# Batch 0's first steps by halves of its tokens, a weight load issued ahead of the first save, and another order of the stacking transfers

## Chip, cores and metric

One core of a Trainium2 chip runs the whole kernel. The metric is the device time of one execution in microseconds; lower is better. Inputs and outputs lie in the chip's main memory (HBM).

## What is computed

Eight batches (`B = 8`) of 256 tokens with 256 features pass two layers, all in float32. Cut to what matters:

```python
# layer 0: an adapter whose weights are generated for each batch
dWd = ((h_lang @ Wdd.T + bdd) * 0.1).reshape(B, BN, D)      # BN = 128, D = 256
dWu = ((h_lang @ Wdu.T + bdu) * 0.1).reshape(B, D, BN)
down = relu(einsum('bld,bnd->bln', x, Wd + dWd) + bd)
x = x + einsum('bln,bdn->bld', down, Wu + dWu) + bu
# layer 1: a transformer block, modulated by a condition of each batch
g1, b1, g2, b2, a1, a2 = split(cond, 6)
h = layernorm(x) * g1 + b1
q, k, v = split(h @ W_qkv.T + b_qkv, 3)                     # 16 heads of 16
o = softmax(q k^T / 4) v @ W_o.T + b_o
x = x + o * a1
h = layernorm(x) * g2 + b2
x = x + (gelu(h @ W_f1.T + b_f1) @ W_f2.T + b_f2) * a2
```

## The kernel before

Each engine has its own program, written out by hand; they meet only at semaphores. A product that must keep float32's accuracy is made of three TensorE matmuls of a high and a low part (`three`, L952).

**Weights of layer 0** (to about 50 us). The generator matrices stream in as 16 chunks of 1 MB through a ring of nine slots. TensorE multiplies each chunk as it lands (`delta_chunk`, L1254; `delta_done` counts them), ScalarE copies, TensorE transposes and VectorE adds. The ring's slots are used again later: slot 6 holds the float32 copy of `W_f1` (`wf1_f`) and after it `gelu_f`, slots 0 to 3 hold `q_stack` and `k_stack`.

**The fronts** (to about 116 us): for batch after batch `down` (L967), ScalarE's `relu` (L475), `up` (L976), VectorE's sum `x1_sum` (L729), the statistics (L704, L708, L711), GpSimd's reciprocal root (`rstd`, L366), VectorE's `norm1` (L716), the transposes of the normalised tile (L983; batch 0's at L990), the modulated copies `h1T_hi`, `h1T_f`, `h1T_lo`, and the projections q, k and v. ScalarE and VectorE cut q and k into high and low parts in `qk_parts` (`q_high`, `k_high`, L496; `q_low`, `k_low`, L722). There are two such buffers, so `q_high(b)` of batch 2 and later first waits until the save of batch b-2 has landed (`qk_saved`). Batch 0 differs: its projections have their own functions, and `modulation(0, 4)` (L831, VectorE), which waits for TensorE's `columns(4, ...)` (L1278), stands ahead of its `norm1`.

In the fronts ScalarE also turns `wf1_f` into its high part by quarters (`weights_high`, L531). The first quarter stands right after `k_high(2)` and ahead of `copy_v(2)` (L523) and `relu(5)`. From batch 2 on, pairs of heads of batch 0's attention maxima are woven in (`early_max`: TensorE `max_pair` L1110, VectorE `row_max` L776). The first pair waits for all twelve stacking transfers of batch 0.

**Main loop** (from about 116 us to the end): in round i the scores, exponentials and values of batch i, the maxima of batch i+1, and the MLP of batches i-1 and i-2.

**SyncE's queue** issues every DMA in one order, and a wait there holds all that stands behind it. `save(b)` (L254) writes q and k of a batch to a scratch in HBM, 1 MB. `stack(b, w, dst)` (L262) reads it back into `q_stack` (w = 0) or `k_stack` (w = 1), where three 16-row parts lie under one another, once at partitions 0 to 47 (r = 0) and once at 64 to 111 (r = 1): six DMAs of 16 partitions and 128 KB each. Around the change the queue reads:

```python
            sp.dma_start(wo_f[:, :], wo_in).then_inc(ld_wo, 16)

            save(0)
            sp.wait_ge(ones_set, 2)
            sp.wait_ge(qk_saved[0], 16)
            stack(0, 0, q_stack)
            stack(0, 1, k_stack)
            sp.dma_start(wf1_f[:, :], wf1_in).then_inc(ld_wf1, 16)
            sp.wait_ge(down_done, 4)
            sp.dma_start(wf2_f[:, :], wf2_in).then_inc(ld_wf2, 16)
            save(1)
            save(2)
            sp.wait_ge(dve_cond, 4)
            sp.dma_start(a_scr, a_sb[:, :]).then_inc(a_saved, 16)
            sp.wait_ge(qk_saved[1], 16)
```

After it come `stack(1)`, `save(3)`, `save(4)`, the rows `a12`, `stack_negmax(0)` and `save(5)`.

Of the kernel before, what the change touches and what calls it, by code (L numbers as in the profile page):

```python
# [6 lines left out]
ALU = mybir.AluOpType  # L7
# [5 lines left out]
D = 256  # L13
# [28 lines left out]
NCHUNK = 16  # L42
# [15 lines left out]
M_BANKS = (3, 4, 5)  # L58
# [5 lines left out]
def build(nc, x_tok, x_feat, cols_in, hbd_in, ident_in, base_in, small_w, wc_in, wqkv_in, wf1_in, wdelta_in,  # L64
          wf2_in, wo_in, rows_in, bcrow_in, out):
    ctx = ExitStack()
    with ctx:
# [6 lines left out]
        def sem(name):  # L74
            return ctx.enter_context(nc.semaphore(name))
# [102 lines left out]
            "ld_a12_", "qk_saved", "stacked")]  # L178
        qk_late_saved = sem("qk_late_saved")
        half_hi, half_whole = map(sem, ("half_hi", "half_whole"))  # L180
        ld_last = [sem(f"ld_last{k}") for k in range(KH)]
        ld_ring = [sem(f"ld_ring{i}") for i in range(RING)]
        (delta_done, delta_copied, deltaT_done, delta_ready) = map(sem, (
# [49 lines left out]
        def _(sp):  # L233
# [22 lines left out]
                  .then_inc(qk_late_saved if b >= FRONTS else qk_saved[b % 2], 16)  # L256

            def stack(b, w, dst):
                for r in range(RT):
                    for n, part in enumerate(STACK_PARTS[w]):  # L260
                        row = r * ROWS + n * DH
                        sp.dma_start(dst[b % 2][row:row + DH].rearrange("d e g n -> d e (g n)").bitcast(FP32),  # L262
                                     qk_scr[b, :, r, :, w, part].rearrange("e d n -> d e n")).then_inc(stacked[b % 2], 16)
# [47 lines left out]
            load_x(3, 4, 8)  # L311
            sp.dma_start(rows[:, 1:3], rows_in[:, 1:3]).then_inc(ld_rows, 16)
            sp.dma_start(wo_f[:, :], wo_in).then_inc(ld_wo, 16)

            save(0)
            sp.wait_ge(ones_set, 2)
            sp.wait_ge(qk_saved[0], 16)
            stack(0, 0, q_stack)
            stack(0, 1, k_stack)
            sp.dma_start(wf1_f[:, :], wf1_in).then_inc(ld_wf1, 16)  # L320
            sp.wait_ge(down_done, 4)
            sp.dma_start(wf2_f[:, :], wf2_in).then_inc(ld_wf2, 16)
            save(1)
# [373 lines left out]
        def _(dve):  # L697
# [28 lines left out]
            def x1_sum(b):  # L726
                dve.wait_ge(up_done, b + 1)
                dve.wait_ge(xb_ready, b + 1)
                dve.tensor_tensor(X[:, b], bank2(B_UP), X[:, b], ALU.add).then_inc(x1_ready, 1)  # L729

            def stats1(b):
                stats(b, X[:, b], x1_ready, bn1, bns1_ready, mv1, st1_ready, ve1, ve1_ready)

            def norm1(b):
                if b >= 2:
                    dve.wait_ge(h1tr_done, b - 1)
                normalise(b, h1[b % 2], X[:, b], mv1, rs1, rs1_ready, h1_ready)
# [109 lines left out]
                add_delta(n)  # L847
            add_delta_half(0)
            add_delta_half(1)
            x1_sum(0)  # L850
            stats1(0)
            dve.wait_ge(pe_cond, 3)
            modulation(0, 4)
            norm1(0)
            dve.wait_ge(h1tr_done, 1)
            whole_of(h1T_f, (B_H1, M_BANKS[1]), 0, M_G1, M_B1, 1).then_inc(h1T_f_ready, 1)
            dve.wait_ge(h1T_f_ready, 1)
# [88 lines left out]
        def _(pe):  # L946
# [14 lines left out]
            def down(b):  # L961
                half, at_ = b // (B // 2), b % (B // 2)
                pe.wait_ge(ld_xT[x_group(b)], 16)
                if b >= 1:
                    pe.wait_ge(relu_ready, b)
                for k in range(KT):
                    m = pe.matmul(PS[:, B_DN, 0:P], w_ad[:, b, k * 128:(k + 1) * 128], xT[half][:, at_, k, :],  # L967
                                  start=k == 0, stop=k == KT - 1)
                m.then_inc(down_done, 1)

            def up(b):
                pe.wait_ge(relu_ready, b + 1)
                if b >= 1:
                    pe.wait_ge(x1_ready, b)
                for t in range(TT):
                    m = pe.matmul(PS[:, B_UP, t * D:(t + 1) * D], downT[b % 2][:, t * 128:(t + 1) * 128],  # L976
                                  w_ad[:, b, D:2 * D], start=True, stop=True)
                m.then_inc(up_done, 1)

            def transpose4(out_, x):  # L980
# [6 lines left out]
            def transpose_apart(banks, x):  # L987
                for f in range(KT):
                    for t in range(TT):
                        m = pe.transpose(PS[:, banks[f], t * 128:(t + 1) * 128], x[:, t, f * 128:(f + 1) * 128], ident[:, :])  # L990
                return m

            def early_max(b, place_):
                if b == 2 and place_ == 2:
                    pe.wait_ge(dve_cond, 4)
                if place_ in EARLY_MAX.get(b, ()):
                    max_pair(0, EARLY_MAX[b][place_], M_BANKS[:2])

            def h1_transpose(b):
                pe.wait_ge(h1_ready, b + 1)  # L1000
                if b == 0:
                    transpose_apart((B_H1, M_BANKS[1]), h1[0]).then_inc(h1tr_done, 1)
                    return
                if b == B - 1:
                    pe.wait_ge(h1T_f_ready, b)
                    pe.wait_ge(relu_ready, B)
                    transpose_apart((B_H1, B_DN), h1[1]).then_inc(h1tr_done, 1)
                    return
                pe.wait_ge(h1T_f_ready, b)
                transpose4(bank(B_H1), h1[b % 2]).then_inc(h1tr_done, 1)  # L1010
# [299 lines left out]
            down(0)  # L1310
            pe.wait_ge(delta_ready, NCHUNK // 2 + 1)
            up(0)
            pe.wait_ge(act_cond, 2)
            pe.wait_ge(ld_wc1, 16)
            columns(4, range(4), wc, s2).then_inc(pe_cond, 1)
            down(1)
            h1_transpose(0)
            down(2)
            up(1)
            project_q_first()  # L1320
            project_k_first()
            project_v_first()
# [183 lines left out]
```

## Time and profile before

| | |
|---|---|
| median of 3 runs | 343.6 us (342.95 to 343.76) |
| the profiled execution: its own time | 343.82 us |
| its span, first to last instruction | 342.0 us |
| TensorE busy | 310.3 us (91%) |
| VectorE busy, ScalarE busy | 208.5 us (61%), 207.2 us (61%) |
| GpSimd busy | 106.2 us (31%) |
| DMA queue of the loads and stores | 52.47 MB, 54.9% of 16 engines' span |
| mean granted TensorE clock | 0.985 |

Times in the trace count from the span's start. A busy share is a mean over stages with different limits, so it does not say what a change in one stage is worth. An idle time in brackets stands ahead of an instruction and names what ended it. PE is TensorE, DVE VectorE, ACT ScalarE, POOL GpSimd, SP SyncE. A granted clock of 1.00 is 2.4 GHz, 0.50 is 1.2 GHz. For a DMA, the time from issue to landing takes in what is ahead of it in the queue.

### The profile page before, as it was taken

Reading aid. Unit: us, or ns where it says so; the run is one execution under the profiler, and the core shown is the slowest. Engines: PE = TensorE matmul, PEld = TensorE weight load, DVE = VectorE, ACT = ScalarE, POOL = GpSimd, SP = SyncE. Lnnn points to the kernel's source line nnn. Section 1 sums busy time; section 2 is a strip of 40 time slices with the busy share of each in tenths; the row PEclk is TensorE's granted clock in tenths of the full one; section 3 lists DMA queues with packets and bytes.
Section 4 is the critical chain, followed back from the end, with each engine's and each line's share of the span. In section 5 each row is a group of like instructions: output and inputs, shape, how many; then the busy total and the mean of one; then the engine's idle time right before and its main releaser. Section 6 shows DMA issues by size and latency. Waiting matters only on the chain.

```text
span 342.0 us, 6716 instructions
## 1 busy us (share of the span) xinstructions
PE 310.3 (91%) x2644; PEld 240.3 (70%) x2644; DVE 208.5 (61%) x418; ACT 207.2 (61%) x416; POOL 106.2 (31%) x98
## 2 busy tenths in 40 slices
PE   0698788999699999999999999999999999999996
PEld 0223227977487867868978977977977977967895
DVE  0022225776379786787687686696787777721843
ACT  0314014554376695667777777786886886886661
POOL 4000054654233191290232223223233143143220
PEclk9999998999699999999999999999999999999999
DMA  7999999779897606926516616617607501001010
GB/s 259 424 421 423 421 385 412 310 117 225 353 153 243 209 0 96 230 115 102 82 63 96 92 61 97 93 39 120 94 22 135 94 8 57 2 10 56 1 33 31
DMA packets 18623, 52.89 MB, mean 155 GB/s; under 512 B 2960, under 2 KB 5648, under 8 KB 15136
## 3 DMA queue, kind: packets, MB, share of 16 engines
q1 hardware_dynamic: 18592, 52.47, 54.9%
q8 instruction: 21, 0.34, 0.5%
q14 instruction: 10, 0.08, 0.1%
HBM read 41.82 MB, written 10.50 MB: 153 GB/s over the span
## 4 chain that ended last, share of the span: by engine, by line
PE 71%; DMA 12%; ACT 6%; DVE 6%; SPq 2%; issue 2%; POOL 0%; ACTq 0%; DVEq 0%
PE PS L952 35%; PE PS L1152 9%; PE PS L1134 7%; PE PS L1110 5%; DMA ring<-wdelta_in 5%; PE PS L1254 5%; DMA wf_f<-wf_in 4%; DMA base<-base_in 2%; ACT h2T_hi L488 2%; PE PS L976 2%; PE PS L1162 2%; PE PS L983 2%; SPq L262 1%; PE PS L990 1%; PE PS L967 1%
## 5 line engine op out<-in xcount | busy, mean ns | idle before, releaser
L776 DVE TENSOR_REDUCE negmax<-PS 128x2 f32<-128x512 f32 x128 | 82.4, 686 | 15.5 <-PE PS L1110 12.9
L645 ACT ACTIVATE probs<-PS 128x512 f32<-128x512 f32 x128 | 69.5, 598 | 29.3 <-PE PS L1134 28.5
L366 POOL TENSOR_TENSOR rs<-ve,neghalf 128x2 f32<-128x2 f32 x16 | 13.5, 841 | 91.6 <-DVE ve L711 91.2
L952 PE MATMUL PS<-wf_hi,g_hi 128*128 128x256 f32 x128 | 38.8, 303 | 0.0
L952 PE MATMUL PS<-h2T_hi,wf_hi 128*128 128x256 f32 x124 | 38.2, 308 | 0.0
L1254 PE MATMUL PS<-ring,hbd 128*32 128x512 f32 x128 | 25.5, 766 | 11.9 <-DMA base<-base_in 10.5
L952 PE MATMUL PS<-wf_lo,g_hi 128*128 128x256 f32 x128 | 36.2, 283 | 0.0
L952 PE MATMUL PS<-wf_hi,g_lo 128*128 128x256 f32 x128 | 36.1, 282 | 0.0
L952 PE MATMUL PS<-h2T_lo,wf_hi 128*128 128x256 f32 x124 | 35.0, 282 | 0.0
L952 PE MATMUL PS<-h2T_hi,wf_lo 128*128 128x256 f32 x124 | 34.9, 282 | 0.0
L1152 PE MATMUL PS<-probs,v_all 128*32 128x256 f32 x512 | 34.3, 385 | 0.2 <-ACT probs L645 0.2
L1134 PE MATMUL PS<-q_stack,k_stack 49*128 49x256 f32 x256 | 32.1, 329 | 1.9 <-ACT probs L645 1.3
L1134 PEld LDWEIGHTS PS<-q_stack,k_stack 49*128 49x128 f32 x256 | 19.1, 184 | 15.3 <-ACT probs L645 10.1
L1110 PE MATMUL PS<-k_stack,q_stack 48*128 48x256 f32 x256 | 28.4, 300 | 0.8 <-DVE negmax L776 0.6
L561 ACT ACTIVATE gelu_f<-PS,cols 128x256 f32<-128x256 f32 x64 | 26.5, 465 | 3.2 <-PE PS L1208 3.0
L699 DVE TENSOR_TENSOR g_lo<-gelu_f,g_hi 128x512 fp32r<-128x512 f32 x32 | 22.0, 689 | 8.7 <-ACT g_hi L570 8.7
L952 PEld LDWEIGHTS PS<-wf_hi,g_hi 128*128 128x128 f32 x128 | 24.3, 190 | 3.4 <-DVE g_lo L699 0.2
L1110 PEld LDWEIGHTS PS<-k_stack,q_stack 48*128 48x128 f32 x256 | 19.7, 188 | 9.8 <-DVE negmax L776 8.2
L816 DVE SCALAR_TENSOR_TENSOR w_ad<-PS,base 128x512 f32<-128x512 f32 (+1 forms) x9 | 8.5, 963 | 27.6 <-PE PS L1263 24.7
L952 PEld LDWEIGHTS PS<-h2T_hi,wf_hi 128*128 128x128 f32 x124 | 23.5, 190 | 2.5 <-DVE negmax L776 1.0
L952 PEld LDWEIGHTS PS<-wf_lo,g_hi 128*128 128x128 f32 x128 | 24.5, 191 | 0.0
L952 PEld LDWEIGHTS PS<-wf_hi,g_lo 128*128 128x128 f32 x128 | 24.5, 191 | 0.0
(139 smaller groups left out, 674.5 us busy)
## 6 DMA issues: line engine op xcount, KB each, us to landing
ring<-wdelta_in SPq DMA_DIRECT2D x15, 1024.0 KB, 16.8
qk_scr<-qk_parts SPq DMA_DIRECT2D x7, 1024.0 KB, 6.5
q_stack<-qk_scr SPq DMA_DIRECT2D x48, 128.0 KB, 4.7
k_stack<-qk_scr SPq DMA_DIRECT2D x48, 128.0 KB, 5.0
wf_f<-wf_in SPq DMA_DIRECT2D x2, 1024.0 KB, 13.5
a<-a_scr SPq DMA_DIRECT2D x8, 256.0 KB, 3.2
out<-X SPq DMA_DIRECT2D x7, 256.0 KB, 2.6
ring<-wdelta_in SPq DMA_DIRECT2D x2, 512.0 KB, 17.4
```

What stands on the lines that cost most here:

```text
L366: pool.tensor_tensor(rs[:, :], ve[:, :], neghalf[:, :], ALU.pow).then_inc(rs_ready, 1)
L488: last = act.activation(out_[:, f, :], PS[:, banks[f], 0:P], ACT.Identity, scale=mod[:, g + f, b:b + 1], bias=mod[:, beta + f, b:b + 1])
L561: last = act.activation(gelu_f[:, f, :], PS[:, f1_bank(c, m), f % 2 * P:(f % 2 + 1) * P], ACT.Gelu_apprx_tanh, bias=column(C_BF1 + f))
L645: act.activation(probs[s % 2][:, j].rearrange("p t q -> p (t q)"), bank(S_BANKS[n % 3]), ACT.Exp, scale=DH ** -0.5).then_inc(exp_done, 1)
L699: return dve.tensor_tensor(lo, x, hi.bitcast(FP32), ALU.subtract)
L776: dve.tensor_reduce(negmax[:, :, r * NE * G + e * G + g], bank2(banks[n % len(banks)]), AX.X, ALU.max, negate=True).then_inc(sm_read, 1)
L816: dve.scalar_tensor_tensor(w_ad[:, :, c0:c0 + nc_].rearrange("p b c -> p c b"), at_.rearrange("p (c b) -> p c b", b=B), DELTA_SCALE, base[ ...
L952: m = pe.matmul(out_, lhs[a], rhs[c], start=first and i == 0 and a == c == 0, stop=last and i == n - 1 and a == 1, **kw)
L1110: m = pe.matmul(PS[:, banks[(n + r) % len(banks)], t * P:(t + 1) * P], q_stack[b % 2][row:row + MROW, e, g, t * 128:(t + 1) * 128], k_stac ...
L1134: m = pe.matmul(PS[:, S_BANKS[(n + r) % 3], t * P:(t + 1) * P], k_stack[i % 2][row:row + MROW + 1, e, g, t * 128:(t + 1) * 128], q_stack[i ...
L1152: m = pe.matmul(PS[32 * j:32 * j + 32, VAL, s % 2 * P:(s % 2 + 1) * P], v_all[:, i, t, c:c + 32], probs[s % 2][:, j, t, :], start=t == 0, ...
L1254: m = pe.matmul(PS[to:to + 32, b2 % 2, :], hbd[:, k, :], data[:, k, j, :], start=k == 0, stop=k == KH - 1)
```

## The change

It has three parts.

1. **Batch 0 by halves of 128 tokens.** `up(0)` writes its second half to another PSUM bank and signals after each half. The function `x1_first` takes the place of `x1_sum(0)` and `stats1(0)`, and sums and takes `bn_stats` of one half at a time. The norm signals after each half, and `h1_transpose_first` goes by tokens first. TensorE's order becomes `up(0)`, `down(1)`, `columns`, `up(1)`, transposes, `down(2)`.
2. **The load of `wf1_f`** is issued right after that of `wo_f`, behind a wait for the last chunk's matmuls, and so ahead of `save(0)`.
3. **`stack`** goes over the parts outside and over r inside, for all batches: its six DMAs alternate between the two groups of partitions.

```diff
             def stack(b, w, dst):
-                for r in range(RT):
-                    for n, part in enumerate(STACK_PARTS[w]):
+                for n, part in enumerate(STACK_PARTS[w]):
+                    for r in range(RT):
                         row = r * ROWS + n * DH
...
             sp.dma_start(wo_f[:, :], wo_in).then_inc(ld_wo, 16)
+            sp.wait_ge(delta_done, NCHUNK)
+            sp.dma_start(wf1_f[:, :], wf1_in).then_inc(ld_wf1, 16)
 
             save(0)
...
             stack(0, 1, k_stack)
-            sp.dma_start(wf1_f[:, :], wf1_in).then_inc(ld_wf1, 16)
             sp.wait_ge(down_done, 4)
...
+            def x1_first():
+
+                for t in range(TT):
+                    if t == 0:
+                        dve.wait_ge(up_half, 1)
+                        dve.wait_ge(xb_ready, 1)
+                    else:
+                        dve.wait_ge(up_done, 1)
+                    dve.tensor_tensor(X[:, 0, t], PS[:, (B_UP, M_BANKS[0])[t], t * D:(t + 1) * D], X[:, 0, t], ALU.add)\
+                       .then_inc((x1_half, x1_ready)[t], 1)
+                    if t == 0:
+                        dve.wait_ge(x1_half, 1)
+                        dve.bn_stats(bn1[:, 0, :], X[:, 0, 0, :]).then_inc(bns_half, 1)
+                    else:
+                        dve.wait_ge(x1_ready, 1)
+                        dve.bn_stats(bn1[:, 1, :], X[:, 0, 1, :]).then_inc(bns1_ready, 1)
...
-            x1_sum(0)
-            stats1(0)
+            x1_first()
             dve.wait_ge(pe_cond, 3)
             modulation(0, 4)
-            norm1(0)
+            dve.wait_ge(rs1_ready, 1)
+            for t in range(TT):
+                dve.tensor_scalar(h1[0][:, t, :], X[:, 0, t, :], mv1[:, t, 0:1], rs1[:, t:t + 1],
+                                  ALU.subtract, ALU.mult).then_inc((h1_half, h1_ready)[t], 1)
...
                 for t in range(TT):
-                    m = pe.matmul(PS[:, B_UP, t * D:(t + 1) * D], downT[b % 2][:, t * 128:(t + 1) * 128],
+
+                    at_ = M_BANKS[0] if b == t - 1 else B_UP
+                    m = pe.matmul(PS[:, at_, t * D:(t + 1) * D], downT[b % 2][:, t * 128:(t + 1) * 128],
                                   w_ad[:, b, D:2 * D], start=True, stop=True)
+                    if b == t == 0:
+                        m.then_inc(up_half, 1)
...
+            def h1_transpose_first():
+                for t in range(TT):
+                    if t == 0:
+                        pe.wait_ge(h1_half, 1)
+                    else:
+                        pe.wait_ge(h1_ready, 1)
+                    for f in range(KT):
+                        m = pe.transpose(PS[:, (B_H1, M_BANKS[1])[f], t * 128:(t + 1) * 128],
+                                         h1[0][:, t, f * 128:(f + 1) * 128], ident[:, :])
+                m.then_inc(h1tr_done, 1)
...
             up(0)
+            down(1)
             pe.wait_ge(act_cond, 2)
             pe.wait_ge(ld_wc1, 16)
             columns(4, range(4), wc, s2).then_inc(pe_cond, 1)
-            down(1)
-            h1_transpose(0)
+            up(1)
+            h1_transpose_first()
             down(2)
-            up(1)
             project_q_first()
```

How the instructions stand. On TensorE from batch 0's `down` to its first projection, before (`xT` with `w_ad` is `down`, `w_ad` with `downT` is `up`, `s` with `wc` is `columns`, `ident` with `h` are the transposes):

```order
19 L967 MATMUL PS<-xT_62,w_ad 128x256 x2
20 L976 MATMUL PS<-w_ad,downT_88 128x256 x2
21 L1278 MATMUL PS<-s,wc 128x8 x8
22 L967 MATMUL PS<-xT_62,w_ad 128x256 x2
23 L990 MATMUL PS<-ident,h_0_85 128x128 x4
24 L967 MATMUL PS<-xT_62,w_ad 128x256 x2
25 L976 MATMUL PS<-w_ad,downT_89 128x256 x2
```

and with the change:

```order
19 L995 MATMUL PS<-xT_62,w_ad 128x256 x2
20 L1006 MATMUL PS<-w_ad,downT_88 128x256 x2
21 L995 MATMUL PS<-xT_62,w_ad 128x256 x2
22 L1318 MATMUL PS<-s,wc 128x8 x8
23 L1006 MATMUL PS<-w_ad,downT_89 128x256 x2
24 L1038 MATMUL PS<-ident,h_0_85 128x128 x4
25 L995 MATMUL PS<-xT_62,w_ad 128x256 x2
```

Batch 1's `down` has moved ahead of the `columns`, and its `up` from behind batch 2's `down` to a place ahead of the transposes.

On SyncE's queue from the last of the early loads on, before:

```order
25 L312 DMA rows<-rows_in 128x512
26 L313 DMA wo_f<-wo_in 128x512
27 L254 DMA qk_scr<-qk_parts_56 128x2048
28 L262 DMA q_stack_50<-qk_scr 16x4x512 x6
29 L262 DMA k_stack_52<-qk_scr 16x4x512 x6
30 L320 DMA wf_f<-wf_in 128x2048
31 L322 DMA wf_f<-wf_in 128x2048
32 L254 DMA qk_scr<-qk_parts_57 128x2048
```

and with the change:

```order
25 L313 DMA rows<-rows_in 128x512
26 L314 DMA wo_f<-wo_in 128x512
27 L316 DMA wf_f<-wf_in 128x2048
28 L255 DMA qk_scr<-qk_parts_56 128x2048
29 L263 DMA q_stack_50<-qk_scr 16x4x512 x6
30 L263 DMA k_stack_52<-qk_scr 16x4x512 x6
31 L324 DMA wf_f<-wf_in 128x2048
32 L255 DMA qk_scr<-qk_parts_57 128x2048
```

One weight load (`wf_f` stands for both `wf1_f` and `wf2_f`) has moved past the save and the twelve stacking transfers of batch 0. The other one stays behind them.

## Rows read from the trace of the kernel before

**Rows 1.** The page's second part: granted TensorE clock in 40 slices of 8.55 us

```profile
PEclk9999998999699999999999999999999999999999
```

**Rows 2.** Chain of waits, 65 to 89 us: start us, us, what

```profile
65.21 3.85 DMA qk_scr<-qk_parts
...
74.66 12.49 DMA wf_f<-wf_in
...
88.77 2.08 PE PS L976 x4
```

**Rows 3.** Stretches: busy us (count) of PE, PEld, DVE, ACT, POOL; clock, DMA share, GB/s

```profile
64.00:65.50 1.50, 1.50 (x14) 1.45 (x13) 1.12 (x3) 0.46 (x2) 1.10 (x1) 1.00 0.11 41
70.50:82.00 11.50, 11.37 (x85) 10.77 (x85) 8.30 (x23) 7.83 (x18) 6.36 (x6) 1.00 1.09 147
...
87.00:87.50 0.50, 0.00 (x0) 0.00 (x0) 0.00 (x0) 0.33 (x1) 0.00 (x0) 0.88 1.03 426
94.00:94.50 0.50, 0.50 (x5) 0.50 (x5) 0.03 (x1) 0.08 (x1) 0.00 (x0) 0.80 0.76 205
```

**Rows 4.** DMAs issued at 40.94, 49.94, 69.13, 74.19, 75.13, 76.88, 98.89: us to landing

```profile
xT<-x_feat SPq DMA_DIRECT2D x1, 256.0 KB, 11.4
...
wo_f<-wo_in SPq DMA_DIRECT2D x1, 256.0 KB, 16.0
...
q_stack<-qk_scr SPq DMA_DIRECT2D x1, 128.0 KB, 3.2
...
k_stack<-qk_scr SPq DMA_DIRECT2D x1, 128.0 KB, 9.0
...
wf_f<-wf_in SPq DMA_DIRECT2D x1, 1024.0 KB, 14.5
...
qk_scr<-qk_parts SPq DMA_DIRECT2D x1, 1024.0 KB, 15.2
...
qk_scr<-qk_parts SPq DMA_DIRECT2D x1, 1024.0 KB, 9.8
```

**Rows 5.** PE in order of time: start, us, line, out<-in [idle before]

```profile
52.61 1.85 PE L1278 MATMUL PS<-s,wc 128*128 128x8 f32 x16
...
56.39 0.91 PE L990 MATMUL PS<-ident,h 128*128 128x128 f32 x4 [0.97 <-DVE h L716]
...
64.61 0.60 PE L983 MATMUL PS<-ident,h 128*128 128x128 f32 x4
...
83.85 0.50 PE L1110 MATMUL PS<-k_stack,q_stack 48*128 48x256 f32 x4
84.29 0.66 PE L983 MATMUL PS<-ident,h 128*128 128x128 f32 x4
...
98.66 0.50 PE L1110 MATMUL PS<-k_stack,q_stack 48*128 48x256 f32 x4
```

**Rows 6.** DVE and GpSimd in order of time, batch 0's sum and norm, batch 1's root

```profile
52.81 0.69 DVE L729 TENSOR_TENSOR X<-PS,X 128x512 f32<-128x512 f32 x1 [1.85 <-PE PS L976]
...
55.60 0.73 DVE L716 TENSOR_SCALAR h<-X,mv,rs 128x256 f32<-128x256 f32 x2 [0.73 <-POOL rs L366]
...
62.54 0.70 POOL L366 TENSOR_TENSOR rs<-ve,neghalf 128x2 f32<-128x2 f32 x1 [0.57 <-DVE ve L711]
```

**Rows 7.** ACT and DVE in order of time, batch 3's and batch 5's q

```profile
94.42 0.84 ACT L496 ACTIVATE qk_parts<-PS,cols 128x256 fp32r<-128x256 f32 x2 [3.88 <-PE PS L952]
...
95.29 0.88 DVE L722 SCALAR_TENSOR_TENSOR qk_parts<-PS,cols,qk_parts 128x256 fp32r<-128x256 f32 x2 [1.26 <-ACT qk_parts L496]
...
96.73 1.29 DVE L776 TENSOR_REDUCE negmax<-PS 128x2 f32<-128x512 f32 x2
...
112.23 0.81 ACT L496 ACTIVATE qk_parts<-PS,cols 128x256 fp32r<-128x256 f32 x2
```

**Rows 8.** Chain of waits in the main loop's second round; DMA issued at 138.16

```profile
144.12 0.43 PE PS L1110 x4
...
k_stack<-qk_scr SPq DMA_DIRECT2D x1, 128.0 KB, 5.6
```

More of the change, by code:

```diff
@@ L180, in build @@
         half_hi, half_whole = map(sem, ("half_hi", "half_whole"))
+        up_half, x1_half, bns_half, h1_half = map(sem, ("up_half", "x1_half", "bns_half", "h1_half"))
         ld_last = [sem(f"ld_last{k}") for k in range(KH)]
@@ L729, in x1_sum @@
                 dve.tensor_tensor(X[:, b], bank2(B_UP), X[:, b], ALU.add).then_inc(x1_ready, 1)
+            def x1_first():
[13 more added lines that the diff above has]
+                        dve.bn_stats(bn1[:, 1, :], X[:, 0, 1, :]).then_inc(bns1_ready, 1)
+                dve.wait_ge(bns_half, 1)
+                dve.wait_ge(bns1_ready, 1)
+                for t in range(TT):
+                    last = dve.bn_aggr(mv1[:, t, :], bn1[:, t, :])
+                last.then_inc(st1_ready, 1)
+                dve.wait_ge(st1_ready, 1)
+                dve.tensor_scalar(ve1[:, :], mv1[:, :, 1], EPS, None, ALU.add).then_inc(ve1_ready, 1)
             def stats1(b):
@@ L997, in early_max @@
                     max_pair(0, EARLY_MAX[b][place_], M_BANKS[:2])
+            def h1_transpose_first():
+                for t in range(TT):
+                    if t == 0:
[6 more added lines that the diff above has]
+                m.then_inc(h1tr_done, 1)
             def h1_transpose(b):
                 pe.wait_ge(h1_ready, b + 1)
-                if b == 0:
-                    transpose_apart((B_H1, M_BANKS[1]), h1[0]).then_inc(h1tr_done, 1)
-                    return
                 if b == B - 1:
```

## Prediction

> **What bounds the kernel now.** I read the page's slices first: PE runs at full clock nearly everywhere, and the slices with a lower one lie early [rows 1]. From about 120 us on the chain of waits is PE work, so whatever is won before the main loop should reach the end. Then I read the chain from 65 to 89 us [rows 2]. It leaves the engines for 23 us: the save of batch 0, SyncE's twelve issues of the stacking, the load of `wf1_f` (issued at 74.66, landed at 87.15), ScalarE's first quarter of `wf_hi`, which needs that load, behind it `copy_v(2)`, `relu(5)` and TensorE's `up(5)` at 88.77. A weight that is needed after 120 us holds up the fronts, because its copy stands in ScalarE's order ahead of work that TensorE waits for. TensorE's transposes of 84.29 were its last work before that [rows 5]. Its clock fell at 87.4 and was back at 94.2: the stretches read 0.88 and 0.80 [rows 3]. Of the 5.4 us of work from 88.77 to 94.2 half was lost, 2.7 us.
>
> **The load moved ahead (part 2).** The queue lands its transfers in order: `wf1_f` at 87.15 [rows 2], `wf2_f` at 75.13 + 14.5 = 89.6, `save(1)` at 76.88 + 15.2 = 92.1 [rows 4]. So 1 MB costs 2.5 us. `wo_f`, the last early load, landed at 49.94 + 16.0 = 65.9 [rows 4]. The new wait for the last chunk costs nothing: `down(0)` has run by then. `wf1_f` lands at 68.4, well before ScalarE comes to it behind `k_high(2)`, about when TensorE reaches its first pair at 83.85 [rows 5]. That wait goes entirely.
>
> What is late next? Four things stand behind the load.
>
> 1. `save(0)` was issued at 65.21 and landed at 69.1 [rows 2]. Now 2.5 + 2.5 us stand behind 65.9: it lands at 70.9. That is one end. The other: from 64.0 to 65.5 only 0.11 of the DMA engines was busy [rows 3]; if those few stragglers hold nobody up, the load takes 64.0 to 66.5, the save's bytes 66.5 to 69.0, and with half of the 1.35 us by which 3.85 exceeds 2.5 it lands at 69.6. I take 70.9, since the steps of 2.5 us are steps between landings.
> 2. The stacking of batch 0 took from 69.1 to its last landing at 74.19 + 9.0 = 83.2, 14.1 us [rows 2, 4]. At the same pace it ends at 85.0 (83.7). TensorE's first pair of maxima stood at 83.85 [rows 5], 0.65 us behind it. It now waits.
> 3. `save(1)` landed 92.1 - 83.2 = 8.9 us behind the stacking, with two weight loads between. With one it is 6.4: 91.4 (90.1).
> 4. `q_high(3)` reuses the buffer of `save(1)`. It started at 94.42, 2.3 us after that landing [rows 7], and would now start at 91.4 at the earliest. VectorE has `q_low(3)`, the norm of batch 5 and two maxima behind it in its order, and TensorE's pair at 98.66 [rows 5] needs those maxima. From `q_high(3)` that is 0.84, then 96.73 - 95.29 = 1.44, then 1.29 [rows 7], and an issue: 3.6 us. The pair can start at 95.0 (93.7).
>
> TensorE's own pace is the other bound for that pair. From `up(5)` to it were 98.66 - 88.77 = 9.9 us, 7.2 without the lost clock; the first pair and the transposes before it take 84.95 - 83.85 = 1.1 [rows 5]. From 85.0 this gives 93.3. The buffer ends last, at 95.0. **The sum is 98.66 - 95.0 = 3.6 us.** The stall and its clock would have been worth 3.8 + 2.7 = 6.5 us; the rest goes to the later stacking and to the buffer.
>
> `save(3)`, which `q_high(5)` waits for, landed at 98.89 + 9.8 = 108.7 [rows 4]. Its queue starts from the same landing of `save(1)`, so it comes at 108.0, and `q_high(5)` moves from 112.23 [rows 7] to 108.6: nothing, with 0.6 us to spare.
>
> **Halves of batch 0 (part 1).** The sum of 512 columns took 0.69 us [rows 6]. In halves it starts half an `up` earlier (2.08 us at the low clock [rows 2], so 1.04 at the full one, half of it 0.5) and pays one more start: 0.4 us gained, 0.5 at most, and at worst 0.2 lost, if a half sum costs as much as a whole one. But the norm at 55.60 [rows 6] also waits for `modulation`, which waits for `columns`, which ended at 52.61 + 1.85 = 54.46 [rows 5] and now stand behind `down(1)`, 0.87 us. They end at 55.3, the modulation at 55.5. The norm starts at 55.5 instead of 55.6: the halved statistics gain 0.1 us. `down(1)` itself needs its input, which landed at 40.94 + 11.4 = 52.3 [rows 4], and would start where the `columns` did, at 52.6: nothing, with 0.3 us to spare. The transposes by tokens end half of 0.91 us earlier [rows 5]. `up(1)` now fills the 0.97 us in which TensorE was idle. With it early, GpSimd's root of batch 1, at 62.54, no longer waits 0.57 for VectorE [rows 6], and what stands ahead of it ends 0.5 earlier: it runs from 61.5 to 62.2, the norm behind it takes 0.73, and the transposes of 64.61 [rows 5] start at 62.95, 1.65 us earlier (0.5, if only the transposes' share arrives). TensorE is busy from there to 83.85, so it reaches the first pair at 82.2. And there it waits for the stacking until 85.0. The queue of loads alone sets this time, and an earlier batch 0 can't advance it. **Part 1 is worth nothing here**, hidden by a wait of 2.8 us. Without that wait it would be worth up to 1.65.
>
> **The order of stacking (part 3).** No instruction more or less. In the twelve, a landing came every (83.2 - 72.3) / 11 = 0.99 us, though SyncE issued every 0.47. While they ran the DMA engines were 1.09 busy and moved 147 GB/s, against 426 when full-width loads ran [rows 3]. Something about transfers to 16 partitions costs, and whether neighbours in the other half of the partitions overlap better the trace shows only for one step in six, where r changes: no shorter than the others. I take no change. The ends are the issue spacing of 0.47 us and, upward, 1.4.
>
> The Trainium skill, page "SBUF — State Buffer", section "Can I just issue two DMAs to hit both halves?", states that two DMAs at once, at partitions 0 and 64, gained 6% over one. By that the stacking would end 0.7 us earlier, and the sum would be 4.3 us, for 339.5. The same page's section on the port swizzle gives about 104 GB/s for one transfer to partitions 0 to 15; this trace has 147, so neighbours overlap somewhat already.
>
> **The forecast.** Against the profiled execution's 343.8 us: 343.8 - 3.6 = 340.2 us. The median of the runs, 343.6, lies 0.2 below it, within what can be told: this kernel's measurement tells about 0.3%, 1 us, from no change.
>
> **Rivals.**
>
> *The clock falls in the new wait (22%).* TensorE would stand still from 82.2 to 85.0. In the trace it fell 3.6 us after the first pair, with 1.1 us of work in them [rows 3, 5]; here TensorE would be back 2.8 us after its last work. That is near, and I hold it for somewhat less likely than not. If it falls, another 2.7 us are lost, TensorE's own pace gives 96.0 for the pair, and the gain is 2.7 us: 341.1.
>
> *No stragglers (14%).* The lower ends above: the pair at 93.7, gain 4.9, 338.9.
>
> *Alternating halves overlap (13%).* The stacking then ends at 70.9 + 0.1 + 11 x 0.47 + 3.2 = 79.4, TensorE does not wait and part 1 counts: the pair at 82.2 + 1.1 + 7.2 = 90.5 (the buffer: 89.4). Gain 8.2, 335.6. With 0.78 us between landings it is 5.9, 337.9. Against it: that change of r brought no shorter step before. For it: that the engines are busy while so little moves, and the skill's port rule, by which partitions 0 to 15 and 64 to 79 use different ports, as 0 to 15 and 16 to 31 do.
>
> *Another wait takes most of it (10%).* `down(1)` waits for its input, `save(3)` for its queue, or the scores' first rows for theirs; gain under 1 us, 343.
>
> *Slower: alternating costs (7%).* If landings come every 0.99 + x us, the stacking of batch 0 ends 11x later and so does everything above; in the main loop batch 2's last `k_stack` landed at 138.16 + 5.6 = 143.8, only 0.3 us before its pair at 144.12 [rows 8], which costs 5x - 0.3 again. From x = 0.24 on the gain is gone, from 0.31 on the kernel is slower by over 1 us, and at x = 0.41 (1.4 us) it ends at 346.5.
>
> My own case has the remaining 34%; it is the likeliest. The rivals on either side of it that keep the sign are near, so I put the range at 336.0 to 342.6: it leaves out the full overlap, and above it most of the last two rivals. Faster by over 0.3% 0.82, within 0.11, slower 0.07.
>
> **What would show it.** The load of `wf1_f` landed by 69 and no idle ScalarE before the first `wf_hi`; `save(0)` landed near 70.9 and the last `k_stack` near 85; TensorE idle for 2 to 3 us before its first pair; `save(1)` landed near 91.4 with ScalarE idle until then before `q_high(3)`; batch 1's transposes near 63. I am wrong if the landings of the twelve are not 1.0 us apart, if TensorE does not wait for them, if the low clock stays after 85, or if batch 0's gain reaches the end.

## The result and the profile after

The median is 340.49 us (10 runs, 339.22 to 342.91) against 342.92 us (10 runs) for the kernel before on the same chip. The ratio is 0.994, with a 95% interval of 0.9913 to 0.9967: the change gains 0.3 to 0.9%. The profiled execution took 340.64 us, with a span of 338.9 (before 342.0). One execution of `late_all` below (345.12 us) fell in a slower state of the chip and is left out of its median.

| | before | after |
|---|---|---|
| span | 342.0 us | 338.9 us |
| mean granted TensorE clock | 0.985 | 0.995 |
| TensorE busy | 310.3 us | 307.7 us |
| TensorE's pair that stood at 98.66 | 98.66 | 95.54 |

The pair gains 3.12 us and the span 3.1, so the front alone decides, as [rows 1] suggested. But 0.43 us of it is an offset: `up(0)` starts at 51.24 here and at 51.67 before, and in the traces below anywhere from 51.24 to 52.05. Without it the pair gains 2.7 us, and the medians say 2.4. The kernel before's profiled execution is also one of its slower ones (343.82 us against a median of 342.92), so a comparison with its trace flatters what comes after.

The page's granted clock of the kernel after, in 40 slices of 8.5 us, answers to [rows 1]. Only the slice from 85 to 93 us has a fall. The one of 51 to 60 us has none:

```profile
PEclk9999999999799999999999999999999999999999
```

Kernel after, the chain of waits from 60 to 98 us (start us, us, what), beside [rows 2]:

```profile
63.43 7.23 DMA qk_scr<-qk_parts
70.73 0.33 SPq L263
...
75.82 9.76 DMA k_stack<-qk_scr
85.58 0.14 issue
85.71 0.50 PE PS L1150 x4
...
86.80 1.58 PE PS L1006 x4
...
89.11 3.56 PE PS L980 x24
...
95.61 0.43 PE PS L1150 x4
```

The load is gone from the chain. In its place stand `save(0)`, landed at 70.66 (69.1 before), and the stacking, whose last transfer landed at 85.58 (83.2). From 85.71 on the chain is TensorE's own work, up to the pair at 95.61. No buffer and no wait of VectorE is in it.

Kernel after, DMAs issued at 50.01, 70.73 and 76.81 (us from issue to landing), beside [rows 4]:

```profile
wf_f<-wf_in SPq DMA_DIRECT2D x1, 1024.0 KB, 18.2
...
q_stack<-qk_scr SPq DMA_DIRECT2D x1, 128.0 KB, 3.6
...
qk_scr<-qk_parts SPq DMA_DIRECT2D x1, 1024.0 KB, 13.7
```

So `wf1_f` landed at 68.2, the first stacking transfer at 74.3 and `save(1)` at 90.5. The twelve landings are (85.58 - 74.33) / 11 = 1.02 us apart.

Kernel after, TensorE in order of time (start, us, line, out<-in, idle before), beside [rows 5]:

```profile
52.18 1.03 PE L995 MATMUL PS<-xT,w_ad 128*128 128x256 f32 x4
53.05 1.85 PE L1318 MATMUL PS<-s,wc 128*128 128x8 f32 x16
54.75 1.11 PE L1006 MATMUL PS<-w_ad,downT 128*128 128x256 f32 x4
55.70 0.60 PE L1038 MATMUL PS<-ident,h 128*128 128x128 f32 x4
...
62.61 0.66 PE L1015 MATMUL PS<-ident,h 128*128 128x128 f32 x4 [0.52 <-DVE h L718]
...
81.18 0.81 PE L995 MATMUL PS<-xT,w_ad 128*128 128x256 f32 x3
85.71 0.50 PE L1150 MATMUL PS<-k_stack,q_stack 48*128 48x256 f32 x4 [3.73 <-DMA k_stack<-qk_scr]
```

`down(1)` stands ahead of the `columns` and waits for nothing. `up(1)` fills the gap of 0.97 us before batch 0's transposes. Batch 1's transposes come at 62.61 instead of 64.61. Then TensorE stands still for 3.73 us before its first pair.

Kernel after, stretches from 82.0 to 90.5 us (busy us (count) of PE, PEld, DVE, ACT, POOL; clock, DMA share, GB/s), beside [rows 3]:

```profile
82.00:85.50 3.50, 0.00 (x0) 0.00 (x0) 0.00 (x0) 0.47 (x1) 0.03 (x1) 1.00 1.04 215
...
86.50:87.00 0.50, 0.50 (x5) 0.43 (x4) 0.50 (x2) 0.16 (x1) 0.00 (x0) 0.80 1.11 459
87.00:90.00 3.00, 3.00 (x12) 2.04 (x11) 2.05 (x5) 1.77 (x4) 1.15 (x1) 0.50 1.01 426
90.00:90.50 0.50, 0.50 (x6) 0.50 (x5) 0.47 (x4) 0.00 (x0) 0.16 (x2) 0.79 0.97 410
```

The clock is 2.4 GHz through the wait, falls to 1.2 GHz at 86.7, 1.0 us after the work has begun again, and is back at 90.2. That is 3.5 us at half speed, 1.75 us lost.

Kernel after, ScalarE at its first quarter of `wf_hi` and at batch 3's q, beside [rows 7]:

```profile
80.45 0.64 ACT L533 ACTIVATE wf_hi<-wf_f 128x512 fp32r<-128x512 f32 x1
...
91.28 0.84 ACT L498 ACTIVATE qk_parts<-PS,cols 128x256 fp32r<-128x256 f32 x2 [2.50 <-PE PS L980]
```

The quarter waits for nothing. `q_high(3)` waits for TensorE's projection and not for `save(1)`, which had landed 0.8 us before.

### The profile page after: what moved, and what is told of

It is laid out like the page before. It is cut to its first block, busy times and chain, and to the rows that moved or that the text cites. A ratio compares the mean times of both kernels' runs of the same rounds, so it can differ in the third digit from the quotient of the medians.

```text
span 338.9 us, 6718 instructions
## 1 busy us (share of the span) xinstructions
PE 307.7 (91%) x2644; PEld 237.8 (70%) x2644; DVE 209.3 (62%) x419; ACT 207.4 (61%) x416; POOL 106.2 (31%) x98
## 4 chain that ended last, share of the span: by engine, by line
PE 71%; DMA 13%; ACT 6%; DVE 5%; issue 2%; SPq 2%; POOL 1%; ACTq 0%; DVEq 0%; POOLq 0%
PE PS L980 35%; PE PS L1192 9%; PE PS L1174 7%; DMA ring<-wdelta_in 5%; PE PS L1150 5%; PE PS L1294 4%; DMA k_stack<-qk_scr 3%; DMA base<-base_in 2%; DMA qk_scr<-qk_parts 2%; ACT h2T_hi L490 2%; PE PS L1015 2%; PE PS L1202 2%; PE PS L1006 2%; SPq L263 1%; ACT probs L647 1%
## 5 line engine op out<-in xcount | busy, mean ns | idle before, releaser
L802 DVE TENSOR_REDUCE negmax<-PS 128x2 f32<-128x512 f32 x128 | 82.4, 686 | 19.3 <-PE PS L1150 16.8
L1294 PE MATMUL PS<-ring,hbd 128*32 128x512 f32 x128 | 26.5, 657 | 11.4 <-DMA base<-base_in 10.9
```

The source lines that it names most:

```text
L802: dve.tensor_reduce(negmax[:, :, r * NE * G + e * G + g], bank2(banks[n % len(banks)]), AX.X, ALU.max, negate=True).then_inc(sm_read, 1)
L1294: m = pe.matmul(PS[to:to + 32, b2 % 2, :], hbd[:, k, :], data[:, k, j, :], start=k == 0, stop=k == KH - 1)
```

## The experiments

Each kernel was timed in five rounds against the kernel before on the same chip. The runs went in three groups, with these medians of the kernel before: 342.85 us in the first (`part2_only`, `part3_only`, `parts12`, `busy`), 343.0 in the second (`late_loads`, `late_loads_b`, `behind_save`, `late_all`) and 342.18 in the third (`best`, `best_b`, `parts13`, `full_again`).

What they say together, with the profiled execution of each. "Low clock" is the stretch at 1.2 GHz next to the first pair. "Pair" is the start of the one that stood at 98.66, counted from the start of `up(0)`, which takes the offsets out:

| kernel | wait for the stacking | low clock | pair | span | median, ratio [95%] |
|---|---|---|---|---|---|
| before | none | 87.4 to 94.2 | 46.99 | 342.0 | |
| the change | 3.73 | 86.7 to 90.2 | 44.30 | 338.9 | 340.49, 0.994 [0.9913, 0.9967] |
| `full_again` | 3.24 | about 85.0 to 91.8 | 45.12 | 340.0 | 341.28, 0.9967 [0.9949, 0.9985] |
| `parts12` | 2.48 | about 84.5 to 91.3 | 44.40 | 339.4 | 340.46, 0.993 [0.9904, 0.9957] |
| `part2_only` | 1.03 | none | 42.25 | 336.9 | 339.82, 0.9907 [0.9881, 0.9934] |
| `busy` | filled | none | 43.14 | 338.2 | 339.96, 0.9916 [0.9889, 0.9942] |
| `best_b` | 0.73 | none | 40.90 | 336.0 | 337.25, 0.985 [0.9835, 0.9866] |
| `best` | 0.47 | none | 39.83 | 335.1 | 336.46, 0.9831 [0.9815, 0.9848] |

**`part2_only`: the kernel before with the load moved, and nothing else.**

```diff
             sp.dma_start(wo_f[:, :], wo_in).then_inc(ld_wo, 16)
+            sp.wait_ge(delta_done, NCHUNK)
+            sp.dma_start(wf1_f[:, :], wf1_in).then_inc(ld_wf1, 16)
...
             stack(0, 1, k_stack)
-            sp.dma_start(wf1_f[:, :], wf1_in).then_inc(ld_wf1, 16)
```

> Only the earlier load of wf1_f is made; batch 0 and the stacking order are as before. My theory: the load's place carries the whole gain and an earlier batch 0 ends in TensorE's wait for the stacking. TensorE reaches its first pair of maxima at 83.4 to 83.9, the last k_stack lands at 85.0 to 85.6, the wait is 1.2 to 2.2 us instead of 3.7, and the time is 2.5 to 4 us under the kernel before, within 1 us of the full change. Rival: the 1.6 to 2 us that batch 0 won reach the end, and this kernel is 1.5 us or more slower than the full change, 1 us or less under the kernel before.

Measured: 339.82 us, all of the change's gain or more. TensorE's row of the first pair, ScalarE's of `q_high(3)` and TensorE's of the later pair:

```profile
84.22 0.50 PE L1111 MATMUL PS<-k_stack,q_stack 48*128 48x256 f32 x4 [1.03 <-DMA k_stack<-qk_scr]
...
90.27 1.57 ACT L497 ACTIVATE qk_parts<-PS,cols 128x256 fp32r<-128x256 f32 x4 [2.98 <-DMA qk_scr<-qk_parts]
...
93.92 0.50 PE L1111 MATMUL PS<-k_stack,q_stack 48*128 48x256 f32 x4 [0.99 <-DVE negmax L777]
```

TensorE waits 1.03 us, where 1.2 to 2.2 were expected, because the last `k_stack` landed at 84.1 and not at 85.0 or later. Otherwise the forecast's fourth step stands here as it was written. `q_high(3)` waits for the landing of `save(1)`, and the pair follows 3.65 us later. TensorE keeps 2.4 GHz, so its own pace isn't the bound.

**`part3_only`: the kernel before with the new order of stacking.**

```diff
-                for r in range(RT):
-                    for n, part in enumerate(STACK_PARTS[w]):
+                for n, part in enumerate(STACK_PARTS[w]):
+                    for r in range(RT):
```

> Only the order of the stacking transfers is changed. My theory: the pace of the twelve does not depend on it. They land 0.97 to 1.03 us apart, the load of wf1_f still ends the wait of ScalarE at 87 to 88, and the time is within 0.5 us of the kernel before. Rival: alternating costs, as the stacking with it took 14.9 us from the save's landing against 14.1; then wf1_f lands 0.8 us later and so does the end.

Measured: 342.4 us, ratio 0.9994 [0.9975, 1.0013]: no difference. Its first and last stacking transfers (issued at 68.58 and 73.64) took

```profile
q_stack<-qk_scr SPq DMA_DIRECT2D x1, 128.0 KB, 3.5
...
k_stack<-qk_scr SPq DMA_DIRECT2D x1, 128.0 KB, 9.2
```

The landings go from 72.1 to 82.8, 0.98 us apart against 0.99 before. The stall for `wf1_f` remains: TensorE stands still for 3.60 us behind it (3.82 before).

**`parts13`: the full change with the load left at its old place.**

```diff
-            sp.wait_ge(delta_done, NCHUNK)
-            sp.dma_start(wf1_f[:, :], wf1_in).then_inc(ld_wf1, 16)
...
             stack(0, 1, k_stack)
+            sp.dma_start(wf1_f[:, :], wf1_in).then_inc(ld_wf1, 16)
```

> The full change without the moved load: halves and new stacking order alone. My theory: the whole wait for wf1_f (landed at 87.15) stays, the earlier batch 0 ends in it, and only save(0), issued earlier and landed by 68.5 instead of 69.1, advances the load by 0.5 to 0.8 us: 0.3 to 1.0 us under the kernel before. Rival: batch 0's 1.6 us reach the end.

Measured: 342.18 us against 342.18, ratio 1.0006 [0.9987, 1.0024]. The 0.3 to 1.0 us that were expected do not show. Batch 1's transposes do come 1.6 us earlier, counted from `up(0)`, but TensorE spends this at the old stall, now behind a first pair at 82.71:

```profile
82.71 0.50 PE L1149 MATMUL PS<-k_stack,q_stack 48*128 48x256 f32 x4
87.83 1.33 PE L1005 MATMUL PS<-w_ad,downT 128*128 128x256 f32 x4 [4.03 <-ACT downT L476]
```

One trace can mislead here. In this profiled execution the clock was low for 3.4 us behind the stall, against 6.8 in the kernel before's, and the later pair stands 44.72 us after `up(0)`, 2.3 us earlier than there, though the medians are equal.

**`parts12`: the full change with the old order of stacking.**

```diff
-                for n, part in enumerate(STACK_PARTS[w]):
-                    for r in range(RT):
+                for r in range(RT):
+                    for n, part in enumerate(STACK_PARTS[w]):
```

> The full change without the new stacking order. My theory: within 0.3 us of the full change, the stacking takes 14.1 to 14.9 us from the landing of the save. Rival (alternating costs 0.8 us): last k_stack at 84.8, time 0.8 us below the full change. Other rival (alternating helps): 0.5 us or more above it.

Measured: 340.46 us, as the full change. Its first pair waits longer than that of `part2_only`, and begins at 1.2 GHz, as its 0.80 us against 0.50 shows:

```profile
84.88 0.80 PE L1150 MATMUL PS<-k_stack,q_stack 48*128 48x256 f32 x4 [2.48 <-DMA k_stack<-qk_scr]
```

**`full_again`: the change as it is, on the chip of the third group.**

> The full change once more, on the chip of best, best_b and parts13, to compare them with. Both theories: 339.5 to 341 us, 2 to 3 under the kernel before. Best is 4 us or more under it if my theory holds.

Measured: 341.28 us against 342.18. That is 0.9 us under the kernel before, where 2 to 3 were expected; its interval and that of the first measurement overlap. In its profiled execution the clock was low for longer than in the first one, and the pair came 0.8 us later.

**`busy`: the full change with 28 matmuls without use ahead of the first pair.** They write to a bank that is free there. No part of the computation is left out.

```diff
             def early_max(b, place_):
                 if b == 2 and place_ == 2:
                     pe.wait_ge(dve_cond, 4)
+                    keep_busy(M_BANKS[0], 28)
```

> The full change, and 28 matmuls of 128x256 without use (a bank that the pair overwrites) in TensorE's order ahead of the first pair of maxima, 3.4 us inside its wait of 3.7. My theory: what ended last after that wait was TensorE's own pace at the low clock (86.7 to 90.2, 1.75 us lost). With it busy the clock stays at 1.00, the pair that stood at 95.6 comes at 93.9 to 94.2, where q_high(3)'s wait for save(1) (landed 90.5, 3.6 us ahead) is next; 1.4 to 1.7 us under the full change. Rival: the buffer of save(1) or VectorE already ended last, the clock costs nothing: within 0.3 us of the full change.

Measured: 339.96 us, 0.5 under the full change. `parts12`, the nearest kernel of the same group, stands at 340.46, and the intervals overlap. TensorE in order of time, with ScalarE's `q_high(3)` between:

```profile
82.21 3.70 PE L1166 MATMUL PS<-wqkv_hi 128*128 128x256 f32 x28
85.84 0.50 PE L1151 MATMUL PS<-k_stack,q_stack 48*128 48x256 f32 x4
...
91.32 1.57 ACT L498 ACTIVATE qk_parts<-PS,cols 128x256 fp32r<-128x256 f32 x4 [2.42 <-DMA qk_scr<-qk_parts]
...
94.97 0.50 PE L1151 MATMUL PS<-k_stack,q_stack 48*128 48x256 f32 x4 [0.42 <-DVE negmax L802]
```

With the wait filled the clock stays at 2.4 GHz, and the bound that was forecast returns: `save(1)`, `q_high(3)`, and the pair 3.65 us behind it. The expected 1.4 to 1.7 us were too much: `save(1)` landed at 91.24 here and not at 90.5, so this bound stands only 0.6 us (95.54 - 94.97) under what the low clock gives, or 1.2 us counted from `up(0)`. The six executions of `parts12` agree with such a price: the three with a mean granted clock of 0.998 to 1.000 took 339.94 to 340.25 us, the three with 0.984 to 0.990 took 340.67 to 341.28.

**`late_loads`: the full change, but both MLP loads go behind `save(2)`, and ScalarE's quarters of `wf1` stand later.**

```diff
-            sp.wait_ge(delta_done, NCHUNK)
-            sp.dma_start(wf1_f[:, :], wf1_in).then_inc(ld_wf1, 16)
...
-            sp.wait_ge(down_done, 4)
-            sp.dma_start(wf2_f[:, :], wf2_in).then_inc(ld_wf2, 16)
             save(1)
             save(2)
+            sp.dma_start(wf1_f[:, :], wf1_in).then_inc(ld_wf1, 16)
+            sp.wait_ge(down_done, 4)
+            sp.dma_start(wf2_f[:, :], wf2_in).then_inc(ld_wf2, 16)
```

> The full change, but both loads wf1_f and wf2_f are issued behind save(1) and save(2), and ScalarE's four quarters of wf1_hi stand later, behind relu(6) and in the last two fronts. Nothing stands between the stacking and save(1), and no load ahead of save(0). My theory (gain is lost where the load stands ahead of save(0) and of save(1)): save(0) lands by 68.5, the last k_stack at 82.5 to 83.5, save(1) 2.5 to 3 us behind it; TensorE waits 1 us or less for the first pair at full clock, q_high(3) does not wait; the pair that stood at 98.66 comes at 91 to 92, and the time is 336.0 to 336.9 us, 3.5 to 4.5 under the full change. Rival: something else in the fronts, ScalarE's order or VectorE, ends as late as the buffer did: 1.5 us or less under the full change.

Measured: 337.76 us, ratio 0.9858 [0.9822, 0.9894], 0.9 us above what was expected. The first pair stands at 83.72 after a wait of 1.48 us, and the clock doesn't fall. What was overlooked is the small store to `a_scr`. Both loads are now issued right ahead of it: it landed at 94.73, and ScalarE waited 1.8 us for it.

**`late_loads_b`: the same places for the loads and quarters on the kernel before, without parts 1 and 3.**

> The same later loads on the kernel before, so without the halves of batch 0 and with the old stacking order. My theory: the stacking (83.2) is still what TensorE's first pair comes right behind, so batch 0's 1.6 us bring at most the earlier issue of save(0): 0.3 to 1.0 us slower than late_loads, 336.6 to 337.6 us. Rival: with the wait gone the halves bring all of their 1.6 us: 1.5 us or more slower than late_loads.

Measured: 338.88 us, ratio 0.9907 [0.9875, 0.9939], 1.1 above `late_loads`, where 0.3 to 1.0 was expected. Its first pair stands at 83.56 and waits for nothing.

**`late_all`: `late_loads`, and the loads of `rows` and `wo` also go behind `save(2)`.**

```diff
-            sp.dma_start(rows[:, 1:3], rows_in[:, 1:3]).then_inc(ld_rows, 16)
-            sp.dma_start(wo_f[:, :], wo_in).then_inc(ld_wo, 16)
...
             save(2)
+            sp.dma_start(rows[:, 1:3], rows_in[:, 1:3]).then_inc(ld_rows, 16)
+            sp.dma_start(wo_f[:, :], wo_in).then_inc(ld_wo, 16)
```

> late_loads, and the loads of rows 1 and 2 and of wo_f (0.5 MB) also behind save(2); GpSimd waits for the rows only at their first use. My theory: save(0) lands 1.0 to 1.2 us earlier still, by 67.5, the last k_stack at 81.5 to 82.5, TensorE does not wait or by 0.3 us at most, and batch 0's halves now count: 0.5 to 1.0 us under late_loads, 335.3 to 336.2 us. Rival: save(0) is then bound by its own issue at 63.4 or the 4 MB ahead of it, and nothing comes of it: within 0.3 us of late_loads.

Measured: 339.36 us, ratio 0.9898 [0.9864, 0.9931]. That is a miss by 3.2 us. The first pair is at 82.28 without a wait and the later one at 90.91, the earliest of all. Then the gain is lost. ScalarE, and TensorE behind it:

```profile
94.72 0.63 ACT L532 ACTIVATE wo_hi<-wo_f 128x512 fp32r<-128x512 f32 x1 [3.23 <-DMA a_scr<-a_sb]
```

```profile
PE PS L1149 <- DVE negmax L801: 2.8, 2, 2.5
```

(The second fence is the table of waits from 84 to 105 us: total, times, longest.) `wo_hi` waits 3.2 us for the small store to `a_scr`, which is now issued right behind all four loads, and TensorE waits for the maxima behind it, 2.5 us at 101.8. `late_loads` shows the same wait smaller, 1.8 us on ScalarE and 0.83 us on TensorE. So the trace shows why the earlier pair brings nothing. It does not show why the median is 1.6 us above that of `late_loads`: the profiled execution is the fastest of this kernel, 338.03 us, as fast as the one of `late_loads` (338.07), and the intervals overlap.

**`behind_save`: the full change, but `wf1_f` is issued right behind `save(0)` instead of ahead of it.**

```diff
-            sp.wait_ge(delta_done, NCHUNK)
-            sp.dma_start(wf1_f[:, :], wf1_in).then_inc(ld_wf1, 16)
 
             save(0)
+            sp.dma_start(wf1_f[:, :], wf1_in).then_inc(ld_wf1, 16)
```

> The full change with the load of wf1_f right behind save(0) instead of ahead of it; wf2_f stays behind the stacking. The bytes of the load fill the time in which the queue waited for the save's landing. My theory: save(0) lands 2.5 us earlier than in the full change, but the load delays the stacking by 1 to 1.5 us: last k_stack 1 to 1.5 us earlier (84.1 to 84.6), save(1) too, the time 1 to 1.5 us under the full change. Rival: only the queue's total of bytes counts, and the time is that of the full change within 0.4 us.

Measured: 337.04 us, ratio 0.9849 [0.9818, 0.988], some 3 us under the full change, where at most 1.5 was expected. TensorE's rows of the two pairs, with ScalarE's `q_high(3)` between:

```profile
82.46 0.50 PE L1149 MATMUL PS<-k_stack,q_stack 48*128 48x256 f32 x4 [0.29 <-DMA k_stack<-qk_scr]
...
88.23 1.57 ACT L497 ACTIVATE qk_parts<-PS,cols 128x256 fp32r<-128x256 f32 x4 [2.71 <-DMA qk_scr<-qk_parts]
...
91.88 0.50 PE L1149 MATMUL PS<-k_stack,q_stack 48*128 48x256 f32 x4 [0.71 <-DVE negmax L801]
```

`save(0)` landed at 68.4. The load behind it landed at 63.99 + 8.5 = 72.5, but the stacking was over at 82.3, 13.9 us after the save's landing, as if there were no load. Its bytes fill a time in which the change's queue has next to nothing to move. Here are two stretches of the change (the first two lines) and the same two of `behind_save`, with the GB/s at the end:

```profile
68.00:70.00 2.00, 2.00 (x12) 1.48 (x11) 1.08 (x4) 0.88 (x2) 1.26 (x1) 1.00 0.40 168
70.00:72.00 2.00, 2.00 (x19) 2.00 (x18) 1.90 (x6) 1.65 (x5) 0.87 (x1) 1.00 0.26 29
...
68.00:70.00 2.00, 2.00 (x11) 1.30 (x10) 1.25 (x4) 0.70 (x2) 1.27 (x1) 1.00 0.96 393
70.00:72.00 2.00, 2.00 (x19) 2.00 (x18) 1.73 (x6) 1.64 (x5) 0.69 (x1) 1.00 1.03 218
```

TensorE hardly waits, ScalarE has its weight in time (`wf_hi` at 80.63), and the buffer of `save(1)` is the bound.

**`best`: `behind_save`, and `wf2_f` also goes behind the saves and the store.** It lets `save(1)` land earlier, and keeps the store ahead of the load, since `late_loads` and `late_all` had waited for it.

```diff
-            sp.wait_ge(down_done, 4)
-            sp.dma_start(wf2_f[:, :], wf2_in).then_inc(ld_wf2, 16)
             save(1)
             save(2)
             sp.wait_ge(dve_cond, 4)
             sp.dma_start(a_scr, a_sb[:, :]).then_inc(a_saved, 16)
+            sp.wait_ge(down_done, 4)
+            sp.dma_start(wf2_f[:, :], wf2_in).then_inc(ld_wf2, 16)
```

> The full change with wf1_f right behind save(0) and wf2_f behind save(1), save(2) and the small store of a_scr, so that neither load stands ahead of a transfer that a front waits for. My theory: the stacking ends as in behind_save (82.4), save(1) lands 2.5 us earlier than there, by 86, q_high(3) no longer waits (2.7 us there), ScalarE does not wait for a_scr (1.8 us in late_loads), and the time is 0.8 to 1.4 us under behind_save: 335.6 to 336.3 us. Rival: TensorE and VectorE take turns there without room, and it is within 0.3 us of behind_save.

Measured: 336.46 us, ratio 0.9831 [0.9815, 0.9848]. It beats both kernels: 5.7 us under the kernel before and 4.8 under the change in the same group. That it also beats `behind_save` is not shown: the ratios are 0.9831 and 0.9849, and their intervals overlap. Its chain of waits:

```profile
83.01 0.14 issue
83.14 0.51 PE PS L1149 x4
83.65 0.59 PE PS L1014 x4
...
88.85 0.50 PE PS L1149 x4
...
91.85 0.43 PE PS L1149 x4
```

Nothing of DMA is left in it between the two pairs. From the first to the later pair are 8.6 us, near TensorE's own pace of 1.1 + 7.2 = 8.3.

**`best_b`: the load places of `best` on the kernel before, without parts 1 and 3.**

> The same two places of the loads on the kernel before, so without the halves of batch 0 and with the old stacking order. My theory: the halves gain where no wait covers them; here TensorE comes to its first pair 1.3 to 1.6 us later than in best and the stacking (83.2) does not hold it: 1.0 to 1.6 us slower than best. Rival: the halves are worth nothing anywhere: within 0.4 us of best.

Measured: 337.25 us, ratio 0.985 [0.9835, 0.9866], 0.8 above `best`, between the 1.0 to 1.6 that was expected and the rival's 0.4, and each of its runs (337.04 to 337.74) lies above each of `best` (336.18 to 336.95). The trace agrees: `save(0)` is issued 12.98 us after `up(0)` there and 12.17 in `best`.

## Why the prediction was right, and where not

The time was forecast as 340.2 us and measured as 340.49. Most steps held; the one that named what ends last did not. That the time came out so near is in part luck. The gain was forecast as 3.6 us and subtracted from 343.8, a profiled execution that lies 0.9 us above the median of ten, 342.92. The gain measured is 2.4 us by the medians (0.9 in the third group) and 2.7 us by the traces counted from `up(0)` (46.99 - 44.30).

**The stall goes: right.** `wf1_f` was to land at 68.4 and landed at 68.2. ScalarE's first quarter of `wf_hi` ran at 80.45 without a wait. `part2_only` and `parts13` show that this part makes all of the gain.

**`save(0)` late: right.** 70.9 forecast, 70.66 measured. `part2_only`, `parts12`, the change and `full_again` issue this save at 64.64, 63.84, 63.43 and 63.62, and it lands at 70.9, 70.8, 70.7 and 70.6. The load ahead of it sets the landing, not the front.

**The stacking: right in kind, 0.8 us short.** 14.1 us was taken from [rows 2, 4], and 14.9 measured. Over the kernels this figure went from 13.2 (`part2_only`) to 14.9, for the same twelve transfers. What makes this spread stays open. TensorE's wait was forecast at 2.8 us and was 3.73.

**`save(1)` behind the stacking: 1.5 us too long.** 6.4 us forecast, 90.5 - 85.58 = 4.9 measured. Together with the step before, from the landing of `save(0)` to that of `save(1)`, the forecast has 20.5 us, and the traces have 19.8 (the change), 19.3 (`part2_only`) and 20.2 (`busy`). The sum of the two steps is steadier than each: the last stacking landing wanders between the saves, and where it comes late, `save(1)` follows it sooner. The forecast had taken the split of one execution for a fixed one.

**What ends last: this step failed.** "The buffer ends last, at 95.0." In the change's trace the pair at 95.54 waited for TensorE's own work at a low clock: 85.71 + 1.1 + 7.2 + 1.75 = 95.8. The buffer would have let it start at 90.5 + 3.7 = 94.2. This is the first rival, with a forecast of 96.0 for the pair, a gain of 2.7 us and 341.1 us. It had 22% and should have had more than the main case. `parts12` and `full_again` show the low clock too, and it lasted longer there. The forecast's buffer step is real: `part2_only`, `busy` and `behind_save` each show `q_high(3)` waiting for `save(1)` and the pair 3.65 us later. It is only the lower of two bounds about 1 us apart, so the time came out near the forecast though the clock ended it.

**Part 1 is worth nothing: right.** Batch 1's transposes came 2.0 us earlier in the trace, 1.57 without the offset, against 1.65 forecast. Its composition was other than told, as the low clock of [rows 1] from 51 to 60 us also goes. From `up(0)` to those transposes it is 11.35 to 11.37 us in all nine traces with part 1, and the clock stands at 1.00 there. In the five without it the way takes 12.94 us (before), 12.86, 12.65, 12.16 (`best_b`) and 12.14, and each has about 3.4 us at 1.2 GHz between 54 and 60 us. Stretches of `best_b` and of the change (busy us, then clock, DMA share, GB/s):

```profile
55.00:56.00 1.00, 1.00 (x4) 0.51 (x2) 0.39 (x2) 0.00 (x0) 0.58 (x1) 0.50 1.06 426
...
54.00:60.00 6.00, 5.63 (x41) 5.02 (x41) 4.39 (x13) 3.33 (x7) 3.55 (x4) 1.00 1.03 414
```

How much of the 0.8 to 1.6 us comes from the halves and the order, and how much from the clock, no run tells apart. All of it ends in the wait for the stacking, which it makes longer. `part2_only` has a lower median than the full change, but the intervals of the two overlap: that part 1 and its longer wait cost 0.6 us is likely, not shown. Where the queue leaves room part 1 counts: `best` over `best_b`, 0.8 us (these two also differ in the order of stacking); of `late_loads` over `late_loads_b`, 1.1 us, the intervals overlap.

**The order of stacking: right.** The landings are 0.99 us apart before, 0.98 in `part3_only` and 1.02 in the change, and `part3_only` stands at 0.9994 [0.9975, 1.0013]. The 6% that the Trainium skill's page "SBUF — State Buffer", section "Can I just issue two DMAs to hit both halves?", gives for two DMAs at partitions 0 and 64 did not appear for these transfers of 16 partitions.

**The value of the whole stall, 6.5 us, from the other side.** `best` has neither the stall, nor the low clock, nor the wait for the buffer. From its first pair to the later one are 91.78 - 83.14 = 8.6 us, in `best_b` as well (92.58 - 83.96), and 98.66 - 83.85 = 14.8 before [rows 5]. So in these executions the stall with its clock was worth 6.2 us.

**What was not seen: the third place.** The forecast weighed the load ahead of `save(0)` against the load behind the stacking. Right behind `save(0)` it costs nothing. That this was worth 3 us beside the chosen place came out only by trying it.

## What to carry to other kernels

When a late load stalls an engine, don't only move it earlier. Look in the queue for a place where a landing is awaited anyway, such as between a save and the reads that wait for it; there its bytes cost nothing, while ahead of the save they cost their full time. When a stall is taken away, work out the next two bounds and the clock in the new wait: here the two lay about 1 us apart, and the waits of 2.48, 3.24 and 3.73 us went with 3.5 to 6.8 us at half clock. A front that gets faster ahead of a wait set by the queue only lengthens that wait, so fix the queue first and time the front's change after it.

## What the runs showed of the hardware that was not expected

- **The clock around a wait.** Waits of 0.47, 0.73, 1.03 and 1.48 us before the first pair (`best`, `best_b`, `part2_only`, `late_loads`) left the clock at 2.4 GHz. Those of 2.48, 3.24 and 3.73 us were each followed or ended by a fall to 1.2 GHz, which came 0.4 us before the work (`parts12`, `full_again`) or 1.0 us into it (the change), and lasted 6.8, 6.8 and 3.5 us. The longest wait had the shortest stretch of low clock, so the length of the wait alone doesn't give the price. Nor does a short wait rule a fall out: in the trace of the kernel before the clock fell at 56.7 us, behind a wait of 0.97 us, and in that of `part2_only` at 54.2, where TensorE's last wait had been 0.66 us ahead of `up(0)` at 51.67.
- **A transfer that costs nothing.** 1 MB issued right behind a save of 1 MB added nothing to the stacking behind them (13.9 to 14.4 us from the save's landing, against 14.1 before and 13.2 to 14.9 with the load ahead of the save), while the same 1 MB ahead of the save put its landing off by 2.4 us: it came 70.66 - 51.24 = 19.4 us after `up(0)` in the change and 68.4 - 51.43 = 17.0 in `behind_save`.
- **Slow stacking for all orders.** Twelve transfers of 128 KB to 16 partitions each landed 0.98 to 1.02 us apart in the three traces compared for the order, about 130 GB/s, against 426 GB/s in stretches with full-width loads, whether neighbours lay in the same half of the partitions or in alternating ones. Over all traces the pace goes from 0.88 us (`behind_save`) to 1.06 (`full_again`), and what sets it stays open.
